# Folded layer-0 biases by TensorE, two weight loads fewer, and a new order of steps, in a two-layer graph attention kernel

## The chip, the cores and the metric

One Trainium2 chip, all 8 of its cores, two graphs on each core and no traffic between cores. The metric is device time in microseconds of the slowest core. A difference of 2% is 3.7 us here. The engines are called TensorE (PE; its weight loads PEld), VectorE (DVE), ScalarE (ACT), GpSimd (POOL) and SyncE (SP, which only issues DMAs here).

## The reference, cut to what matters

```python
# layer 0, x: [16, 512, 256], adj: [16, 512, 512]
q = x @ Wq + bq;  k = x @ Wk + bk
scores = where(adj == 0, -1e18, einsum('bod,bid->boi', q, k) / 16)
attn = where(adj == 0, 0, softmax(scores))
x = layernorm(x + einsum('boi,bie->boe', attn, x) @ Wc) * gamma + beta
# layer 1: 8 heads of 32
logits = einsum('bhqd,bhkd->bhqk', q1, k1) / sqrt(32) + log(clip(adj, 1e-8))
out = softmax(logits) @ v1, all heads, then @ Wo.T + bo
return layernorm(x + out) * gamma + beta
```

Layer 0 is computed folded. With A = Wq Wk^T the scores are x A x^T plus terms of the biases: Wk bq is added to x A (the "key bias"), Wq bk becomes an extra column of Wc (the "query bias", which only enters a bound on the row maximum), and bq . bk enters the same bound.

## The kernel before, in words

Each core takes two graphs, g = 0 and 1; 512 nodes are four tiles of 128 (t or k), 256 channels two chunks (c or e). Every engine runs its own in-order program. The list ORDER (lines 35 to 89) names the steps, as (g, step, indices), and each engine's `follow` (line 340) goes through the whole list and issues what it has to do for each step. So the order on each engine is the order in the list, also on SyncE and GpSimd, and a step that waits holds all that stands behind it on the same engine. There is no dynamic scheduling; semaphores join the engines. Four PSUM banks, MISC, are dealt out in turn to the steps of MISC_DRAIN (line 94): a step can be filled by TensorE when the step four places before it has been emptied by ScalarE or VectorE.

The steps near the change:

- fold (lines 458 to 463): A = Wq Wk^T from the transposed weights WQT and WKT, four fp32 matmuls of 256 columns, into the bank FOLD. "prepare folded": ScalarE rounds A to fp32r, A_high (680), VectorE writes the rest, A_low (807).
- "split" (694, 839, 1037): the same pair XTH and XTL from the transposed x, whose load is x_t (420). Of graph 0 VectorE makes XTL, of graph 1 GpSimd.
- "prepare bias": VectorE makes the two folded biases and bq . bk by five multiply-sums (817) of the untransposed weights with bias rows spread over the partitions, then floor_bias (820), then Wc_low (822, 824) after ScalarE's Wc_high (684, 685).
- "q0" (497; drained at 698 and 849): x A, for each chunk six fp32r matmuls of 512 columns. "u" (516, 727): x Wc by tiles, six matmuls of 258 columns. "bias" (861): ABSENT, a bf16 mask, from adj. "max0" (527, 529, 869): a row maximum. "floor" (732), "shift0" (875, 739), "scores0" (539 to 544, exponential at 744), "context0" (552, 883 to 891), "stats0" (897; inverse root on GpSimd at 1042 and 1044), "norm0" (902: xn, one tensor_scalar for each tile, 128x256), "transpose" (561, ScalarE at 753 and 754, VectorE's XNL at 855).
- "residual" (1055, 1058) on GpSimd: xn times gamma plus a row, in place, two operations of 128x1024. It waits for xn, for both transposes and for the spread rows. "clip" (865): adj clipped, in place.
- Layer 1: "q1", "k1" (497, 698, 849), "v" (585, 722); "max1" (597, 908) 16 row maxima for each group of four heads, "mrow1" (603, 913); "scores1" (618, exponential at 766, mask at 1067 on GpSimd or at 921 on VectorE), "values1" and "denominators1" (637), "reciprocal", "normalise", "project" (661), "output" and "norm1" (987) for graph 0, "centre" and "finish" for graph 1.
- SyncE issues the loads (428 to 443) and then, in list order, "q1" and "k1": twelve DMAs each that stack the heads (386), "mrow1": one (400), "ones_row": one (406), and the stores. scores1 waits for all of these of its graph.

Of the kernel before, what the change touches and what calls it, by code (L numbers as in the profile page):

```python
# [1123 lines left out]
```

## Time and profile before

| | us |
|---|---|
| median of 3 runs | 185.83 (185.31 to 189.15) |
| the profiled execution | 183.84 |
| its span (core 5, the slowest) | 181.9 |
| spans of all cores | 177.2 to 181.9 |
| busy, TensorE matmul | 151.3 (83%) |
| busy, VectorE | 128.6 (71%) |
| busy, ScalarE | 72.4 (40%) |
| busy, GpSimd | 84.1 (46%) |

The span goes from a core's first to its last instruction. All rows are of core 5 where no other core is named. Times in rows are microseconds from the span's start; a clock of 1.00 is TensorE's full 2.4 GHz, 0.50 is 1.2 GHz. In a name such as "PE misc L597" the number is the line of the kernel.

### The profile page before, as it was taken

To read this page: it belongs to the slowest core of one execution; us is meant where nothing else is said; L and a number is where in the kernel's file an instruction comes from. 1 tells how busy PE (TensorE), PEld (TensorE's weight loads), DVE (VectorE), ACT (ScalarE), POOL (GpSimd) and SP (SyncE) were. 2 spreads that over 40 slices of the span, in tenths; PEclk is the share of its full clock that TensorE was granted. 3 is DMA by queue.
4 is the path that set the end of the run, shared out by engine and by line. 5 is a ranking of instruction groups with operands and counts; after the bars stand their busy time and mean duration, and the time that the engine had idled before them with its cause. 6 is when DMAs were issued, how large, how long until landed. Compare 5 with 4: busy or idle time off the path is not lost.

```text
span 181.9 us, 2381 instructions; the slowest of 8 cores (177.2 to 181.9 us)
## 1 busy us (share of the span) xinstructions
PE 151.3 (83%) x812; PEld 88.7 (49%) x812; DVE 128.6 (71%) x269; ACT 72.4 (40%) x137; POOL 84.1 (46%) x54
## 2 busy tenths in 40 slices
PE   0766599999999899984899979999898997898720
PEld 0545377789776457762666227323222324431720
DVE  1066432297567879899667498858989888697784
ACT  2215243512744210153156626553469644551200
POOL 1000141194000000129938945989570887999360
PEclk9999969999999999999699999999999999999685
DMA  5899995000002444443124430444100000000113
GB/s 135 219 307 255 231 310 184 6 2 4 2 4 58 107 109 102 109 97 89 28 58 102 102 87 5 99 103 106 45 4 0 2 2 0 4 0 0 58 58 115
DMA packets 11467, 15.03 MB, mean 83 GB/s; under 512 B 2112, under 2 KB 6592, under 8 KB 11456
## 3 DMA queue, kind: packets, MB, share of 16 engines
q1 hardware_dynamic: 11456, 14.89, 31.0%
q8 instruction: 6, 0.10, 0.2%
q14 instruction: 5, 0.04, 0.1%
HBM read 7.48 MB, written 1.05 MB: 47 GB/s over the span
## 4 chain that ended last, share of the span: by engine, by line
PE 62%; DVE 14%; DMA 9%; ACT 6%; issue 4%; SPq 4%; DVEq 0%; ACTq 0%
PE scores L618 11%; PE misc L497 8%; PE misc L552 8%; DMA P<-x_t 8%; PE values L637 7%; PE denominators L637 7%; PE misc L539 5%; DVE mx L908 5%; PE misc L597 4%; PE misc L661 4%; DVE XNL L855 3%; ACT PR L766 2%; PE misc L516 2%; PE misc L585 2%; PE misc L527 1%
## 5 line engine op out<-in xcount | busy, mean ns | idle before, releaser
L1067 POOL TENSOR_TENSOR PR<-PR,ADJ 128x1024 f32<-128x1024 f32 x21 | 50.5, 2422 | 19.6 <-ACT PR L766 19.5
L908 DVE TENSOR_REDUCE mx<-misc 128x1 f32<-128x512 f32 x64 | 40.1, 679 | 8.0 <-PE misc L597 7.9
L766 ACT ACTIVATE PR<-scores 128x512 f32<-128x512 f32 x64 | 34.8, 597 | 23.9 <-PE scores L618 23.5
L618 PE MATMUL scores<-QS,KS 97*128 97x512 f32 x64 | 24.5, 451 | 2.7 <-ACT PR L766 2.1
L618 PEld LDWEIGHTS scores<-QS,KS 97*128 97x128 f32 x64 | 10.1, 187 | 22.7 <-ACT PR L766 16.0
L1042 POOL TENSOR_TENSOR ve<-mv,eps 128x2 f32<-128x2 f32 (+1 forms) x6 | 2.2, 372 | 34.9 <-DVE mv L897 33.6
L597 PE MATMUL misc<-K1H,Q1H 32*128 32x512 f32 x64 | 14.4, 495 | 3.8 <-DVE nm L913 3.2
L637 PE MATMUL denominators<-PR,ones 128*32 128x512 f32 x128 | 16.6, 600 | 0.3 <-DVE PR L921 0.3
L637 PE MATMUL values<-PR,V 128*32 128x512 f32 x128 | 16.6, 601 | 0.0
L921 DVE TENSOR_TENSOR PR<-PR,ADJ 128x1024 f32<-128x1024 f32 x11 | 14.6, 1353 | 1.1 <-ACT PR L766 1.1
L552 PE MATMUL misc<-U,P 128*128 128x257 f32 x64 | 14.9, 385 | 0.3 <-ACT P L744 0.3
L552 PEld LDWEIGHTS misc<-U,P 128*128 128x128 f32 x64 | 11.8, 189 | 2.9 <-ACT P L744 0.9
L1037 POOL TENSOR_TENSOR XTL<-P,XTH 128x512 fp32r<-128x512 f32 x2 | 2.5, 1280 | 20.7 <-ACT XTH L694 20.7
L597 PEld LDWEIGHTS misc<-K1H,Q1H 32*128 32x128 f32 x64 | 5.7, 181 | 12.2 <-issue 4.0
L698 ACT ACTIVATE Q1H<-misc,cols 128x512 fp32r<-128x512 f32 x4 | 2.8, 691 | 18.6 <-PE misc L497 18.5
L744 ACT ACTIVATE P<-misc 128x512 f32<-128x512 f32 x8 | 4.8, 599 | 12.4 <-PE misc L544 12.4
L461 PE MATMUL values<-PR 128*128 128x256 f32 x8 | 3.8, 653 | 5.8 <-DMA PR<-L_gnn_Wk 5.8
L869 DVE TENSOR_REDUCE bounds<-misc 128x1 f32<-128x512 f32 x8 | 5.3, 686 | 4.1 <-PE misc L529 4.0
L855 DVE TENSOR_TENSOR XNL<-X,XNH 128x512 fp32r<-128x512 f32 x4 | 6.6, 1681 | 2.1 <-ACT X L754 1.9
L527 PE MATMUL misc<-XTH,Q0H 128*128 128x512 f32 x16 | 6.2, 472 | 2.1 <-ACT U L727 1.8
L539 PE MATMUL misc<-Q0H,XTH 128*128 128x512 f32 x16 | 7.3, 453 | 0.4 <-ACT P L744 0.3
L637 PEld LDWEIGHTS denominators<-PR,ones 128*32 128x32 f32 x128 | 3.1, 108 | 7.5 <-issue 6.0
(137 smaller groups left out, 279.9 us busy)
## 6 DMA issues: line engine op xcount, KB each, us to landing
ADJ<-adj_t SPq DMA_DIRECT2D x2, 1024.0 KB, 14.4
KS<-K1H SPq DMA_DIRECT2D x32, 64.0 KB, 2.0
QS<-Q1H SPq DMA_DIRECT2D x32, 64.0 KB, 2.0
P<-x_t SPq DMA_DIRECT2D x2, 512.0 KB, 10.0
X<-x SPq DMA_DIRECT2D x2, 512.0 KB, 15.0
KS<-K1L SPq DMA_DIRECT2D x16, 64.0 KB, 2.0
QS<-Q1L SPq DMA_DIRECT2D x16, 64.0 KB, 2.0
out<-X SPq DMA_DIRECT2D x4, 256.0 KB, 2.2
```

The costliest lines, as they stand in the source:

```text
L497: mm = pe.matmul(bank[:], w[:, k, P * c:P * (c + 1)], s[:, k, :], start=(n == 0), stop=(n == len(terms) - 1))
L527: pe.matmul(bank[:], Q0H[g][:, c, quarter(t)], XTH[g][:, c, :], start=(c == 0), stop=False)
L539: pe.matmul(bank[:], kk[g][:, c, quarter(k)], qq[g][:, c, :], start=(n == 0), stop=False)
L552: mm = pe.matmul(bank[:, 0:D + 1], P0[g][:, k, quarter(t)], U[g][:, k, 0:D + 1], start=(k == 0), stop=(k == T - 1))
L597: pe.matmul(bank[:], Q1H[part, group, quarter(t)], K1H[part, group, :], start=True, stop=True).then_inc(misc_filled, 1)
L618: pe.matmul(ST[n][:], KS[g][:, h, quarter(k)], QS[g][:, h, :], start=True, stop=True).then_inc(scores_filled, 1)
L637: mm = pe.matmul(bank[DK * h:DK * (h + 1), :], w, PR[quad % WEIGHT_BUFFERS][:, h, :], start=(k == 0), stop=(k == T - 1))
L766: act.activation(PR[quad % WEIGHT_BUFFERS][:, h, :], ST[n][:], ACT.Exp, scale=SCALE1).then_inc(exp_done, 1)
L855: dve.tensor_tensor(XNL[g][:, c, :], X1T[g][:, c, :], XNH[g][:, c, :].bitcast(F32), ALU.subtract).then_inc(rows_split[g], 1)
L908: dve.tensor_reduce(mx1[g][:, group, h, t:t + 1], misc_bank(g, "max1", group, n)[:], AX.X, ALU.max, negate=True).then_inc(misc_drained["dv ...
L921: dve.tensor_tensor(w, w, clipped, ALU.mult).then_inc(masked_dve, 1)
L1067: pool.tensor_tensor(w, w, clipped, ALU.mult).then_inc(masked_pool, 1)
```

## The change

The two folded biases and bq . bk are made by TensorE: ten fp32 matmuls with a single moving column (or, for bq . bk, with bq widened to 128 columns as the weight), right after the fold and from the weights it has already loaded. VectorE copies the result at the start of "prepare folded", ahead of A_low. The loads of bias_rows and of the two untransposed weights go; bq and bk come with the small tensor cols (5 rows become 7), whose load is now the first. The list ORDER is another one from end to end.

```diff
-COLS = ("L1_gnn_bq", "L1_gnn_bk", "L1_gnn_bv", "L0_gnn_gamma", "L0_gnn_beta")
+COLS = ("L1_gnn_bq", "L1_gnn_bk", "L1_gnn_bv", "L0_gnn_gamma", "L0_gnn_beta", "L0_gnn_bq", "L0_gnn_bk")
...
# SyncE
+            sp.dma_start(cols[:], channel_cols).then_inc(cols_loaded, DMA)
             for w, src in ((WQT, wq0_t), (WKT, wk0_t)):
                 sp.dma_start(w, src.rearrange("(c p) e -> p c e", p=P)).then_inc(folded_loaded, DMA)
             load_xt(0)
-            sp.dma_start(bias0, bias_rows.broadcast_to([P, len(BIAS_ROWS), D])).then_inc(bias_loaded, DMA)
-            for w, src in zip(raw_weights[:2], (wq0, wk0)):
-                sp.dma_start(w, src.rearrange("(c p) e -> p c e", p=P)).then_inc(natural_loaded, DMA)
             sp.dma_start(raw_weights[RAW_C0], wc0.rearrange("(c p) e -> p c e", p=P)).then_inc(first_loaded, DMA)
             load_adj(0)
-            sp.dma_start(cols[:], channel_cols).then_inc(cols_loaded, DMA)
             load_xt(1)
...
# TensorE, after the fold
+            pe.wait_ge(cols_loaded, DMA)
+            for n, (weights, bias) in enumerate(((WKT, BQ0), (WQT, BK0))):
+                for c in range(C):
+                    for e in range(C):
+                        pe.matmul(BIASES0[:, C * n + c:C * n + c + 1], weights[:, e, P * c:P * (c + 1)],
+                                  cols[:, bias, e:e + 1], start=(e == 0), stop=(e == C - 1))
+            pe.wait_ge(bq_widened, C)
+            for e in range(C):
+                product = pe.matmul(BIAS_PRODUCT, bq_wide[:, e, :], cols[:, BK0, e:e + 1],
+                                    start=(e == 0), stop=(e == C - 1))
+            product.then_inc(biases_multiplied, 1)
...
# VectorE, before masked_bf
+            dve.wait_ge(consts_set, CONSTS)
+            dve.wait_ge(cols_loaded, DMA)
+            for e in range(C):
+                dve.tensor_scalar(bq_wide[:, e, :], ones[:], cols[:, BQ0, e:e + 1], None,
+                                  ALU.mult).then_inc(bq_widened, 1)
...
                 if part == "folded":
+                    dve.wait_ge(biases_multiplied, 1)
+                    dve.tensor_copy(biases0[:], BIASES0).then_inc(bias_summed, 1)
+                    dve.tensor_scalar(floor_bias[:], BIAS_PRODUCT, MAX_FLOOR, None, ALU.subtract).then_inc(bias_summed, 1)
                     dve.wait_ge(weight_high, 1)
...
                 elif part == "bias":
-                    dve.wait_ge(bias_loaded, DMA)
-                    dve.wait_ge(natural_loaded, NATURAL_LOADS * DMA)
...
-                        dve.scalar_tensor_tensor(out=terms, in0=left, scalar=1.0, in1=right, op0=ALU.mult,
-                                                 op1=ALU.mult, accum_out=total).then_inc(bias_summed, 1)
-                    dve.wait_ge(bias_summed, 2 * C + 1)
-                    dve.tensor_scalar(floor_bias[:], bias_product[:], MAX_FLOOR, None, ALU.subtract)
+                    dve.wait_ge(bias_summed, 2)
```

Of the list, the pieces that the prediction speaks of (each "-" line is the old stretch, each "+" line the new one; "m n" stands for (0, 'max1', group, n), the rest as in the list):

```diff
-(0,split,0) (0,split,1) (0,prepare,folded) (0,prepare,bias) (0,q0,0) (0,q0,1) (0,u,0) (0,u,1) (0,bias) (1,split,0) (0,u,2) (0,u,3) (1,split,1) (0,max0,0) (0,max0,1) (0,ones_row) ... (0,floor) (0,shift0)
+(0,prepare,folded) (0,split,0) (0,split,1) (0,prepare,bias) (0,q0,0) (0,q0,1) (0,bias) (0,u,0) (0,u,1) (1,split,0) (0,u,2) (1,split,1) (0,u,3) (0,floor) (0,max0,0) ... (0,shift0)
...
-(0,norm0) (1,u,0..3) (0,transpose,0) (1,max0,0) (0,transpose,1) ... (1,shift0) (0,k1,0) (1,clip) (0,k1,1) (0,q1,0) (1,scores0,0) (1,scores0,1) ... (0,clip)
+(0,norm0) (1,u,0..2) (0,clip) (1,u,3) (0,transpose,0) (1,max0,0) (0,transpose,1) ... (1,shift0) (0,q1,0) (0,k1,0) (1,scores0,0) (1,scores0,1) ... (1,clip) ... (0,k1,1) ... (1,scores0,3) (0,ones_row)
...
-(1,stats0) m14 m15 (1,residual) (0,q1,1) (0,v,0) (1,norm0) m0 m1 m2 (1,transpose,0) (0,residual) (1,transpose,1) (0,v,1) (0,mrow1,0) m3 m4 m5 m6 (1,q1,0) (1,k1,0) m7 m8 (0,scores1,0,0)
+(1,stats0) (0,residual) m14 m15 (0,q1,1) (1,residual) (1,norm0) (0,mrow1,0) (1,ones_row) m0 m1 m2 (1,transpose,0) (1,transpose,1) (0,v,0) (0,v,1) m3 m4 m5 (1,q1,0) m6 m7 (0,scores1,0,0) (1,k1,0)
...
-(1,mask,1,0) (1,mask,1,1) (1,mask,2,0) (1,ones_row) (0,reciprocal,1,0) (1,scores1,1,1)
```

The masks that VectorE takes from GpSimd are the same eleven in both lists.

## Rows read from the trace of the kernel before

**Rows 1.** The spans of two of the cores, with their mean granted clock.
```profile
core 3: 179.5 us, clock 0.966
core 5: 181.9 us, clock 0.957
```

**Rows 2.** The page: TensorE's busy tenths and granted clock in 40 slices.
```profile
PE   0766599999999899984899979999898997898720
...
PEclk9999969999999999999699999999999999999685
```

**Rows 3.** Timeline of TensorE, front (start, us, engine, line, operation, count, [idle before]).
```profile
5.76 3.78 PE L461 MATMUL values<-PR 128*128 128x256 f32 x8 [5.76 <-DMA PR<-L_gnn_Wk]
11.14 0.70 PE L497 MATMUL misc<-XTH,A_high 128*128 128x512 f32 x2 [1.60 <-DVE A_low L807]
...
13.51 0.61 PE L497 MATMUL misc<-XTL,A_high 128*128 128x512 f32 x2
...
22.34 0.73 PE L527 MATMUL misc<-XTH,Q0H 128*128 128x512 f32 x2 [1.77 <-ACT U L727]
...
26.94 0.39 PE L539 MATMUL misc<-Q0H,XTH 128*128 128x512 f32 x1
```

**Rows 4.** The chain that ended last, in order of time (start, us, what).
```profile
7.61 13.77 DMA P<-x_t
...
81.47 5.26 DVE XNL L855 x2
```

**Rows 5.** Windows: us, busy of the five engines, clock, DMA share, GB/s.
```profile
12.00:16.00 4.00, 2.56 (x13) 1.85 (x12) 3.22 (x14) 1.88 (x4) 0.00 (x0) 1.00 0.99 280
```

**Rows 6.** Timeline of TensorE on core 3, front.
```profile
11.36 1.19 PE L497 MATMUL misc<-XTH,A_high 128*128 128x512 f32 x2 [1.97 <-DVE A_low L807]
...
16.62 0.63 PE L516 MATMUL misc<-Wc_high,XTH 128*128 128x258 f32 x2
...
24.21 0.39 PE L539 MATMUL misc<-Q0H,XTH 128*128 128x512 f32 x1
```

**Rows 7.** Timeline of TensorE around the hole.
```profile
86.98 0.50 PE L597 MATMUL misc<-K1H,Q1H 32*128 32x512 f32 x1 [3.19 <-DVE nm L913]
87.67 0.99 PE L497 MATMUL misc<-XNH,Wq_high 128*128 128x512 f32 x2 [0.19 <-DVE mx L908]
...
92.61 0.73 PE L618 MATMUL scores<-QS,KS 97*128 97x512 f32 x2
```

**Rows 8.** Timelines of GpSimd and VectorE, 76 to 84 us.
```profile
76.80 1.01 POOL L1044 TENSOR_TENSOR rstd<-ve,minus_half 128x4 f32<-128x4 f32 x1
81.04 2.40 POOL L1055 TENSOR_TENSOR xn<-xn,spread 128x1024 f32<-128x1024 f32 x1 [3.23 <-PE misc L561]
...
78.18 1.38 DVE L902 TENSOR_SCALAR xn<-X,mv,rstd 128x256 f32<-128x256 f32 x4
```

**Rows 9.** Timeline of SyncE's DMA issues, front.
```profile
2.76 0.43 SPq L433 DMA_DIRECT2D PR<-L_gnn_Wq_natural  x1
```

**Rows 10.** Timeline of VectorE, front.
```profile
13.95 0.15 DVE L820 TENSOR_SCALAR floor_bias<-bias_product 128x1 f32<-128x1 f32 x1
```

**Rows 11.** Fold's load (min/median/max ns), and timeline rows of two fp32 matmul steps.
```profile
L461 PEld LDWEIGHTS values<-PR x8: 285/337/337, 5.8 to 8.5; 128*128 128x128 f32 x8
...
34.34 1.03 PE L473 MATMUL denominators<-PR 128*128 128x256 f32 x4
...
47.92 0.61 PE L561 MATMUL misc<-ident,xn 128*128 128x128 f32 x4
```

**Rows 12.** Timeline of VectorE at graph 0's first XNL.
```profile
48.89 0.69 DVE L855 TENSOR_TENSOR XNL<-X,XNH 128x512 fp32r<-128x512 f32 x1 [1.90 <-ACT X L754]
```

**Rows 13.** norm1's tensor_scalar (ns; 162.8 to 163.3), and GpSimd's timeline there.
```profile
L987 DVE TENSOR_SCALAR X<-X,mv,rstd x2: 404/1412/2419, 162.8 to 163.3; 128x256 f32<-128x256 f32 x2
...
163.17 2.38 POOL L1067 TENSOR_TENSOR PR<-PR,ADJ 128x1024 f32<-128x1024 f32 x1
```

**Rows 14.** Timeline of TensorE, where scores1 of graph 1 starts.
```profile
130.95 0.70 PE L618 MATMUL scores<-QS,KS 97*128 97x512 f32 x2 [0.64 <-DMA KS<-ones_r]
```

More of the change, by code:

```diff
@@ L35 @@
 ORDER = [
-    (0, 'split', 0), (0, 'split', 1), (0, 'prepare', 'folded'), (0, 'prepare', 'bias'), (0, 'q0', 0), (0, 'q0', 1),
[28 rows of a table removed]
-    (0, 'reciprocal', 0, 2), (0, 'reciprocal', 0, 3), (1, 'max1', 1, 6), (1, 'max1', 1, 7), (0, 'normalise', 0),
[4 rows of a table removed]
-    (0, 'low_output', 0), (1, 'mask', 1, 0), (1, 'mask', 1, 1), (1, 'mask', 2, 0), (1, 'ones_row'),
[3 rows of a table removed]
-    (0, 'reciprocal', 1, 2), (0, 'reciprocal', 1, 3), (0, 'high_output', 1), (0, 'normalise', 1),
-    (1, 'scores1', 4, 1), (1, 'mask', 3, 0), (1, 'mask', 4, 0), (1, 'values1', 1), (0, 'low_output', 1),
@@ L76 @@
-    (1, 'reciprocal', 0, 0), (1, 'reciprocal', 0, 1), (1, 'denominators1', 2), (1, 'denominators1', 3),
-    (1, 'scores1', 5, 0), (0, 'project', 0), (0, 'project', 1), (1, 'scores1', 5, 1), (0, 'stats1', 0),
-    (1, 'values1', 2), (1, 'scores1', 6, 0), (0, 'project', 2), (0, 'project', 3), (1, 'sums_v', 0),
-    (1, 'values1', 3), (1, 'scores1', 6, 1), (1, 'scores1', 7, 0), (1, 'high_output', 0), (1, 'values1', 4),
-    (0, 'stats1', 1), (0, 'stats1', 2), (0, 'stats1', 3), (1, 'denominators1', 4), (1, 'reciprocal', 0, 2),
@@ L81 @@
-    (1, 'reciprocal', 0, 3), (1, 'normalise', 0), (1, 'scores1', 7, 1), (1, 'mask', 6, 1), (1, 'mask', 7, 0),
-    (1, 'denominators1', 5), (1, 'low_output', 0), (1, 'values1', 5), (1, 'values1', 6), (0, 'output', 0),
-    (1, 'sums_v', 1), (0, 'norm1', 0), (0, 'norm1', 1), (0, 'output', 1), (0, 'norm1', 2), (1, 'denominators1', 6),
-    (1, 'denominators1', 7), (1, 'part', 0), (1, 'values1', 7), (1, 'part', 1), (1, 'low', 0), (1, 'part', 2),
+    (0, 'prepare', 'folded'), (0, 'split', 0), (0, 'split', 1), (0, 'prepare', 'bias'), (0, 'q0', 0), (0, 'q0', 1),
[32 rows of a table added]
@@ new lines @@
+    (1, 'mask', 0, 1), (1, 'mask', 1, 0), (1, 'mask', 1, 1), (0, 'reciprocal', 1, 0), (0, 'reciprocal', 1, 1),
[3 rows of a table added]
+    (0, 'normalise', 1), (1, 'values1', 0), (1, 'mask', 2, 0), (1, 'mask', 3, 0), (1, 'mask', 4, 0),
+    (0, 'high_output', 1), (1, 'scores1', 4, 0), (1, 'values1', 1), (1, 'scores1', 4, 1), (1, 'denominators1', 2),
+    (1, 'scores1', 5, 0), (1, 'values1', 2), (0, 'low_output', 1), (1, 'denominators1', 3), (1, 'scores1', 5, 1),
+    (0, 'project', 0), (0, 'project', 1), (0, 'stats1', 0), (1, 'scores1', 6, 0), (1, 'reciprocal', 0, 0),
@@ new lines @@
+    (0, 'project', 2), (0, 'project', 3), (1, 'scores1', 6, 1), (1, 'reciprocal', 0, 1), (1, 'reciprocal', 0, 2),
+    (1, 'reciprocal', 0, 3), (0, 'stats1', 1), (1, 'values1', 3), (0, 'stats1', 2), (0, 'stats1', 3),
+    (1, 'sums_v', 0), (1, 'mask', 6, 1), (1, 'normalise', 0), (1, 'scores1', 7, 0), (1, 'mask', 7, 0),
+    (1, 'scores1', 7, 1), (1, 'high_output', 0), (0, 'output', 0), (0, 'output', 1), (1, 'denominators1', 4),
+    (0, 'norm1', 0), (1, 'sums_v', 1), (1, 'values1', 4), (0, 'norm1', 1), (0, 'norm1', 2), (1, 'values1', 5),
@@ L85 @@
+    (1, 'values1', 6), (1, 'denominators1', 5), (1, 'denominators1', 6), (1, 'low_output', 0),
+    (1, 'denominators1', 7), (1, 'values1', 7), (1, 'part', 0), (1, 'part', 1), (1, 'low', 0), (1, 'part', 2),
     (1, 'low', 1), (1, 'part', 3), (1, 'low', 2), (0, 'norm1', 3), (1, 'low', 3), (1, 'project', 0),
@@ L185, in two_layer_graph_attention @@
         A0, Wc0, Wq1, Wk1, Wv1, Wo1 = split_weights
-        RAW_Q0, RAW_K0, RAW_C0 = range(3)
+        RAW_C0 = 2
         cols = sb("cols", [P, len(COLS), C])
-        BQ1, BK1, BV1, G0, B0 = range(len(COLS))
-        key_bias = sb("key_bias", [P, C, 1])
-        query_bias = sb("query_bias", [P, C, 1])
-        bias_product = sb("bias_product", [P, 1])
+        BQ1, BK1, BV1, G0, B0, BQ0, BK0 = range(len(COLS))
+        biases0 = sb("biases0", [P, 2 * C])
+        key_bias, query_bias = (biases0[:, C * n:C * (n + 1)].unsqueeze(2) for n in range(2))
         spread = sb("spread", [P, len(ROWS), D])
@@ L252, in two_layer_graph_attention @@
         WQT, WKT = (PR[3][:, n, :].rearrange("p (c e) -> p c e", c=C) for n in range(2))
-        bias0 = PR[3][:, 2, :].rearrange("p (v e) -> p v e", v=len(BIAS_ROWS))
-        BIAS_Q0, BIAS_K0 = range(len(BIAS_ROWS))
-        bias_terms = [flat[:, D * (n + 1):D * (n + 2)] for n in range(2 * C + 1)]
+        bq_wide = PR[3][:, 2, 0:C * P].rearrange("p (c q) -> p c q", q=P)
         MISC = [ps(f"misc{n}", [P, N]) for n in range(MISC_BANKS)]
@@ L270, in two_layer_graph_attention @@
         rows_added = sem("rows_added")
-        bias_loaded = sem("bias_loaded")
-        natural_loaded = sem("natural_loaded")
+        bq_widened = sem("bq_widened")
+        biases_multiplied = sem("biases_multiplied")
         bias_summed = sem("bias_summed")
@@ L333, in two_layer_graph_attention @@
         part_low = sem("part_low")
[L335 removed]
+        FOLDED_LOADS, REST_LOADS = 2, 4
         CONSTS = 8
@@ L809, in prepare @@
                 elif part == "bias":
-                    dve.wait_ge(bias_loaded, DMA)
-                    dve.wait_ge(natural_loaded, NATURAL_LOADS * DMA)
-                    bq, bk = bias0[:, BIAS_Q0, :], bias0[:, BIAS_K0, :]
-                    sums = [(raw_weights[RAW_K0][:, c, :], bq, key_bias[:, c, :]) for c in range(C)]
-                    sums += [(raw_weights[RAW_Q0][:, c, :], bk, query_bias[:, c, :]) for c in range(C)]
-                    for terms, (left, right, total) in zip(bias_terms, sums + [(bq, bk, bias_product[:])]):
-                        dve.scalar_tensor_tensor(out=terms, in0=left, scalar=1.0, in1=right, op0=ALU.mult,
-                                                 op1=ALU.mult, accum_out=total).then_inc(bias_summed, 1)
-                    dve.wait_ge(bias_summed, 2 * C + 1)
-                    dve.tensor_scalar(floor_bias[:], bias_product[:], MAX_FLOOR, None, ALU.subtract)
+                    dve.wait_ge(bias_summed, 2)
                     dve.wait_ge(weight_high, 2)
```

6 lines of the change are left out of this document (3 added, 3 removed), and 70 rows, old and new, of the table ORDER.

## The prediction

> **What bounds the kernel now.** I read the spans of the cores first: the time is that of core 5, 181.9 us, while core 3, for the same work, needs 179.5 us [rows 1]. The profiled execution took 183.84 us, so 1.94 us lie around the span; the median of the runs shown, 185.83 us, is 1.99 us above it. I work out a difference in the profiled execution and add it to the median.
>
> Then the forty slices of 4.55 us: TensorE has an 8 or a 9 in most from 27 us on, with a 4 at 82 to 86 us and, at 86 to 91, a granted clock of 6 tenths; the only other such clock is at 23 to 27 us [rows 2]. So time is made or lost in two places: the front, up to the first scores0 matmul, and the hole after 82 us.
>
> The front, in the timeline of TensorE: the fold starts at 5.76 us, q0 at 11.14 when A_low is there, and max0 is stopped until 22.34 because its bank waits for ScalarE's copy of U; scores0 starts at 26.94 [rows 3]. ScalarE stood before the cast of the second graph's x_t, which the chain of waits names: 13.77 us, to 21.38 [rows 4]. The clock then falls to the lower level, 1.2 GHz. Core 3 has no such stop, but its q0, twelve matmuls, takes 5.26 us (11.36 to 16.62); from there u, max0 and q0 of graph 1 take 7.6 us, and it reaches scores0 at 24.21, 2.7 us ahead of core 5 [rows 6]. Its span is 2.4 us shorter: the spread of the cores comes from the front.
>
> The hole: VectorE's two XNL subtractions last 5.26 us [rows 4] where the shortest takes 0.69, beside GpSimd's four residual operations, the first at 81.04 for 2.40 us [rows 8, 12]. TensorE idles 3.19 us, then q1 and k1 run at the lower clock from 87.67, and scores1 starts at 92.61 [rows 7].
>
> **The change part by part.**
> *Loads.* Gone are bias_rows and two weights, 256 KB each in SBUF, 0.79 MB, all issued ahead of Wc, adj and the second x_t. The queue moves 280 GB/s there [rows 5], so what is behind lands about 2.8 us earlier; the low end is their three issue slots of 0.43 us, 1.3 us [rows 9]. The second x_t then lands near 18.6 us, before its cast can hold a bank: the stop of 1.77 us and the lower clock behind it, with some 1.9 us lost, go. Gone too are VectorE's five multiply-sums, which end before floor_bias at 13.95 us [rows 10]: they ran beside q0 and held Wc's split, which core 5's fast q0 waited for and core 3's slow one did not.
>
> *cols first.* One issue slot of 0.45 us ahead of the two weights: the fold starts at 6.2 us (bounds 0 and +1 us: I see no row with so small a load first) and ends at 10.0, its 3.78 us unchanged.
>
> *The added matmuls.* Ten fp32 matmuls, which the records show as pairs: 20 loads of 128 columns and 20 matmuls of one column, between the fold and A_low. No row shows a one-column matmul. Below: four transposes of 128 fp32 columns take 0.61 us, the last one's 0.28 in it, so 0.11 apart [rows 11]. Above: the fold's own weight load of 0.337 us, if nothing overlaps. The fold's matmuls stand 0.47 us apart, 3.78 over 8, against 1.03 over 4 for the same shape at 34 us [rows 3, 11]: the fold runs at the lower level, whatever its clock record says. At that level 0.11 becomes 0.22; I take 0.16, the mean of both levels as I don't know when the clock rises: 3.2 us (2.2 to 6.7). "folded" on VectorE now waits for all of them: two tiny operations of 0.15 us as floor_bias [rows 10], A_low as before 0.69, and 0.2 for hand-overs, 1.2 us. ScalarE's A_high is covered by the added matmuls (0.6 us if they were not there). q0 starts at 10.0 + 3.2 + 1.2 = 14.4 us. The splits moved behind "folded" cost nothing: XTH and XTL are made while q0's first matmuls run (0.7 us if not). Widening bq is two operations in VectorE's idle start.
> The Trainium skill, page "TensorE: Matmul & The Clock Gate", section "LDWEIGHTS (loading the stationary operand)", has a load cost its columns over 1.2 GHz, 107 ns: 20 of them would be an estimated 2.1 us and the whole 1.1 us less than mine. No run here shows a stream of bare loads.
>
> *From there.* q0 4.4 us, between 2.98 (core 5, 11.14 to 14.12 [rows 3]) and 5.26 and nearer to the slow end, since all cores but this one ran it slow at least in part after a like pause; then 7.6 us as on core 3, with Wc split by then: scores0 at 26.4 against 26.94, so -0.5 us on the slowest core. Cores like core 3 lose up to 2 us but don't pass it. Ends: 2.2 us and a fast q0 give 24.0, -3.0; 6.7 us and a slow q0 give +3.8.
>
> *The middle of the reordering.* TensorE's work is the same; what counts is who waits. On GpSimd the residual of graph 0 now stands ahead of that of graph 1. It needs nothing late, so it starts as soon as the inverse root is written, 76.80 + 1.01 = 77.8 us on the old clock; norm0 of graph 1 on VectorE comes at 78.2 [rows 8]. The same form of tensor_scalar (L987) takes 0.40 us alone and 2.42 where it starts 0.1 us into a GpSimd operation of 2.38 [rows 13]. The engines alternate, as in the hole: the first xn ends at 80.6, the second at 83.4, all four at 84.1 instead of 79.5. Queued behind them on VectorE are the mrow copy and three maxima, and TensorE has no v in reserve, as both v now stand behind the transposes: it idles from 79.0 to 84.3. XNL of graph 1 then meets the second residual, as it did before, and q1 of graph 1 starts at 91.7 instead of 87.67. Counted to one set of finished work (both v of graph 0, nine maxima, q1 and k1 of graph 1): TensorE has 10.9 us of it from 76.5, idles 6.6 and loses 1.7 to the lower clock, 95.7 against 92.61: +3.1. The ends are -2.7 (norm0 is not held up, below) and +5 (one more GpSimd operation of 2.4 us falls into it).
> *SyncE* has one more issue ahead of mrow, the row of ones, about half a microsecond like the slots above. scores1, which waits for mrow, is 3 us later than before, so it is covered; without that cover it costs itself.
> *Clip of graph 0*, 1.2 us, moves to where VectorE waited 1.9 us for ScalarE's X ahead of the first XNL, at 48.9 us [rows 12]; 1.2 us if that cover is gone.
>
> *Second half.* The ones row of graph 1 is issued long before use, so scores1's wait of 0.64 us at 130.95 goes [rows 14]: -0.6. The masks are split as before. The rest shuffles steps among idle pieces of 0.2 to 1.2 us; I take it at zero, between -1.5 and +1.5.
>
> **Sum.** -0.5 + 3.1 - 0.6 = +2.0 us: 185.8 for the profiled execution, 187.8 for the median. Two per cent, 3.7 us, is about what a measurement of this kernel can tell from no change.
>
> **Rivals.**
> *A, the reordering works: faster.* The place is norm0 of graph 1. If the residual does not hold up this tensor_scalar, xn is there at 79.6, transposes, v and maxima fill TensorE, XNL ends at 86.5 with one GpSimd operation between, and idle plus clock loss are 3.1 us instead of 5.8: -2.7. With -0.5 and -0.6 that is -3.8: 182.0. For it: norm0 never met GpSimd before, and its four rows sum to 1.38 us; against: L987, the same form, did meet it. It decides from the point where xn ends before 80 us.
> The Trainium skill, page "SBUF — State Buffer", section "Who interferes with whom", speaks against A: VectorE and GpSimd hold one shared port pair for a whole instruction, in tensor_scalar's two-port mode and with two SBUF inputs; the 2.42 us of L987 agrees.
> *B, the added matmuls are dear: slower.* 0.337 us each and q0 slow throughout: +3.8 + 3.1 - 0.6 = +6.3, 192.1. For it: the fold runs at the lower level, and single columns leave the array almost idle. Against: loads overlap the matmuls elsewhere.
> *C, the front wins more.* 0.11 us each, q0 fast: -3.0 + 3.1 - 0.6 = -0.5, 185.3.
> *D, the loads don't do what they should.* The small pieces of cols hold the weights a further 1 us, and the second x_t lands no earlier than 21.4; q0 being later, it is not missed: +1.0 on the forecast, 188.8.
>
> **How the numbers follow.** Forecast 0.40, A 0.20, B 0.15, C 0.15, D 0.10. The likeliest gives 187.8, its own range being 185.5 to 190.5. To hold 8 in 10 the range reaches near A and towards B: 182.6 to 191.2. Faster by over 2% (under 182.1): half of A and a little of C, 0.12. Slower by over 2% (over 189.5): most of B and some of the forecast and D, 0.24. Between: 0.64.
>
> **What would show it.** Right: cols landed by 3 us; short TensorE records from 10 to 13 us and q0 near 14.4; max0 without a stop; xn of graph 1 in two pieces of over 2 us beside GpSimd's L1055 and L1058; TensorE idle some 5 us from 79, and q1 of graph 1 near 91. Wrong: four xn in under 2 us while GpSimd runs; the added matmuls under 1.5 or over 5 us; a new hole after 100 us.

## The result, and the profile after

The changed kernel takes 186.03 us (median of 12 runs, 185.21 to 186.64), the kernel before 185.01 beside it; the ratio is 1.0131 [1.0086, 1.0176], 1.3% slower. All ratios here are of fast executions alone, because some executions of every kernel fall into a slower state: so a ratio is not the quotient of the medians, and in the table below the stages are left blank where the profiled execution was a slow one. On the 185.83 us that the prediction started from the ratio is +2.4 us [1.6, 3.3]; +2.0 was forecast, and a median of 187.8, which the measured median, 186.03, does not reach. The sum came out, but by luck: none of its three terms did, being off by +2.5, -1.1 and -1.7 us, and these errors cancelled. The profiled execution took 185.97 us with a span of 183.4.

The spans of two cores, for [rows 1]: now core 1 is the slowest, and core 5, on which I had reckoned, is the fastest.

```profile
core 1: 183.4 us, clock 0.960
...
core 5: 179.2 us, clock 0.947
```

The page's forty slices (of 4.58 us), for [rows 2].

```profile
PE   0497999999999999924979997999998999896720
...
PEclk9999999999999999996699999999999999999785
```

The 6, 6 and 5 and the clock of 6 at the front are gone. The hole is deeper: a 2 and a 4 from 78 us on, where a single 4 stood.

The front, TensorE on core 1, to be laid beside [rows 3 and 6]: start, us, what, and in brackets the idle time before it and what ended it.

```profile
7.02 3.78 PE L455 MATMUL values<-PR 128*128 128x256 f32 x8 [7.02 <-DMA PR<-L_gnn_Wk]
10.60 3.41 PE L462 MATMUL denominators<-cols,PR 128*128 128x1 f32 x16
13.87 0.99 PE L466 MATMUL denominators<-cols,PR 128*128 128x1 f32 x4
15.98 1.19 PE L502 MATMUL misc<-XTH,A_high 128*128 128x512 f32 x2 [1.12 <-DVE A_low L820]
...
21.24 0.63 PE L521 MATMUL misc<-Wc_high,XTH 128*128 128x258 f32 x2
...
28.96 0.39 PE L544 MATMUL misc<-Q0H,XTH 128*128 128x512 f32 x1
```

The same on core 3. It made the added matmuls in about half the time, as cores 4 and 5 did; I call its price for them the cheap one, and that of core 1 and the four other cores the dear one.

```profile
10.63 1.84 PE L462 MATMUL denominators<-cols,PR 128*128 128x1 f32 x16
12.33 0.58 PE L466 MATMUL denominators<-cols,PR 128*128 128x1 f32 x4
14.04 1.19 PE L502 MATMUL misc<-XTH,A_high 128*128 128x512 f32 x2 [1.12 <-DVE A_low L820]
```

From the fold's start to q0 there is no stop but the one for A_low, and max0 no longer waits: the second x_t came in time. But everything is late.

The hole on core 1, for [rows 7, 8]: TensorE.

```profile
85.23 1.97 PE L566 MATMUL misc<-ident,xn 128*128 128x128 f32 x8 [4.76 <-DVE nm L917]
...
93.14 0.73 PE L502 MATMUL misc<-XNH,Wq_high 128*128 128x512 f32 x2 [1.21 <-DVE XNL L859]
...
95.16 0.74 PE L623 MATMUL scores<-QS,KS 97*128 97x512 f32 x2
```

GpSimd there, the residual of graph 0 and then that of graph 1:

```profile
79.43 2.35 POOL L1059 TENSOR_TENSOR xn<-xn,spread 128x1024 f32<-128x1024 f32 x1
81.85 2.34 POOL L1062 TENSOR_TENSOR xn<-xn,spread 128x1024 f32<-128x1024 f32 x1
87.38 2.38 POOL L1059 TENSOR_TENSOR xn<-xn,spread 128x1024 f32<-128x1024 f32 x1 [3.19 <-PE misc L566]
89.83 2.70 POOL L1062 TENSOR_TENSOR xn<-xn,spread 128x1024 f32<-128x1024 f32 x1
```

VectorE there:

```profile
79.83 5.15 DVE L906 TENSOR_SCALAR xn<-X,mv,rstd 128x256 f32<-128x256 f32 x4
...
87.87 5.22 DVE L859 TENSOR_TENSOR XNL<-X,XNH 128x512 fp32r<-128x512 f32 x2 [0.90 <-ACT X L759]
```

The residual of graph 0 and the four xn run side by side for 5.15 us instead of 1.38 [rows 8], TensorE stands for 4.76, and then the second pair of GpSimd and the two XNL meet as they did before [rows 4]. From 96 us to the projections TensorE has fewer pieces of idle time than before; that is taken up below.

So that a change in the front isn't mixed with one behind it, I take from each profile, as means over the 8 cores, the start of the fold and of scores0 on TensorE, the time from there to its first scores1 matmul, and from there to the end of the span. Each ratio is against the kernel before, timed beside that kernel.

| | ratio to before, 95% | median, us | fold | scores0 | scores0 to scores1 | scores1 to end |
|---|---|---|---|---|---|---|
| before | 1 | | 4.91 | 24.38 | 65.98 | 89.07 |
| after | 1.0131 [1.0086, 1.0176] | 186.03 | 6.69 | 27.04 | 66.16 | 88.62 |
| old_biases_new_order | 0.9878 [0.9813, 0.9944] | 181.81 | 5.02 | 24.54 | 66.23 | 87.27 |
| new_biases_old_order | 1.0177 [1.0115, 1.0239] | 187.32 | 6.85 | 27.45 | 66.38 | 88.98 |
| old_second_half | 1.0187 [1.0120, 1.0253] | 188.04 | 6.70 | 26.34 | 66.17 | 91.36 |
| residual0_early | 1.0190 [1.0112, 1.0267] | 187.44 | 6.73 | 26.56 | 67.34 | 87.93 |
| residual1_after_xnl | 0.9968 [0.9928, 1.0008] | 183.33 | 6.80 | 27.20 | 64.68 | 88.50 |
| both_residuals_timed | 0.9834 [0.9765, 0.9904] | 181.10 | 6.56 | 26.12 | 62.41 | 87.77 |
| cols_third | 1.0027 [0.9985, 1.0069] | 183.95 | 4.97 | 24.90 | 66.16 | 88.64 |
| a_low_first | 1.0041 [1.0004, 1.0077] | 184.33 | 6.85 | 25.14 | 66.16 | 88.50 |
| combined | 0.9667 [0.9610, 0.9725] | 179.10 | 5.39 | 22.94 | 62.08 | 88.03 |
| combined_biases_behind_q0 | 0.9860 [0.9806, 0.9914] | 182.75 | | | | |
| old_biases_residuals_timed | 0.9722 [0.9638, 0.9805] | 178.74 | | | | |
| the same again | 0.9636 [0.9577, 0.9694] | 178.51 | 4.94 | 24.52 | 62.03 | 88.19 |

The time is that of the slowest core, so means tell where time goes, and the ratio what it is worth. The scores0 column has chance in it. Six of these kernels have the same loads, added matmuls and copies in the front (after, new_biases_old_order, old_second_half, residual0_early, residual1_after_xnl and both_residuals_timed), and it gives 26.12 to 27.45: it is low where few cores of the profiled execution paid the dear price (two or three of eight at 26.34 and 26.12) and high where many did (five at 27.04, six at 27.20 and 27.45). At the first scores1 the new order has one chunk of k1 of graph 1 and one maximum less behind it, about 1.8 us of TensorE (in the changed kernel a chunk of q1 of the same size takes 1.5 us from 76.65, and a max1 matmul takes 0.25): to the same set of work, after has 66.16 + 1.8 against 65.98, so +2.0 us, and 88.62 - 1.8 against 89.07, so -2.3.

### The profile page after: what moved, and what is told of

It reads as the page before. It is cut to its first block, busy times and chain, and to the rows that moved or that the text cites. A ratio compares the mean times of both kernels' runs of the same rounds, so it can differ in the third digit from the quotient of the medians.

```text
span 183.4 us, 2412 instructions; the slowest of 8 cores (179.2 to 183.4 us)
## 1 busy us (share of the span) xinstructions
PE 153.3 (84%) x832; PEld 94.5 (52%) x832; DVE 133.0 (72%) x262; ACT 72.7 (40%) x137; POOL 84.2 (46%) x54
## 3 DMA queue, kind: packets, MB, share of 16 engines
HBM read 6.69 MB, written 1.05 MB: 42 GB/s over the span
## 4 chain that ended last, share of the span: by engine, by line
PE 68%; DVE 15%; POOL 5%; issue 4%; DMA 3%; ACT 3%; SPq 0%; DVEq 0%; ACTq 0%; POOLq 0%
PE misc L502 10%; PE scores L623 9%; PE misc L557 8%; PE denominators L642 6%; PE misc L544 6%; PE values L642 5%; PE misc L602 4%; DVE mx L912 4%; PE misc L666 3%; PE misc L521 3%; DVE XNL L859 3%; DMA PR<-L_gnn_Wk 3%; DVE xn L906 3%; POOL PR L1071 3%; PE values L455 2%
## 5 line engine op out<-in xcount | busy, mean ns | idle before, releaser
L1071 POOL TENSOR_TENSOR PR<-PR,ADJ 128x1024 f32<-128x1024 f32 x21 | 51.2, 2460 | 19.1 <-ACT PR L771 19.1
L1046 POOL TENSOR_TENSOR ve<-mv,eps 128x2 f32<-128x2 f32 (+1 forms) x6 | 2.8, 464 | 34.0 <-DVE mv L901 33.2
L642 PE MATMUL values<-PR,V 128*32 128x512 f32 x128 | 16.1, 598 | 0.0
L925 DVE TENSOR_TENSOR PR<-PR,ADJ 128x1024 f32<-128x1024 f32 x11 | 15.9, 1470 | 0.0
L602 PE MATMUL misc<-K1H,Q1H 32*128 32x512 f32 x64 | 12.5, 494 | 0.8 <-DVE mx L912 0.4
L602 PEld LDWEIGHTS misc<-K1H,Q1H 32*128 32x128 f32 x64 | 4.9, 181 | 10.2 <-DVE mx L912 4.9
L817 DVE COPY biases<-denominators 128x4 f32<-128x4 f32 x1 | 0.2, 160 | 11.2 <-PE denominators L466 11.2
L853 DVE SCALAR_TENSOR_TENSOR Q0L<-misc,biases,Q0H 128x512 fp32r<-128x512 f32 x4 | 3.0, 752 | 6.1 <-ACT Q0H L703 6.1
L566 PE MATMUL misc<-ident,xn 128*128 128x128 f32 x16 | 3.4, 355 | 4.8 <-DVE nm L917 4.8
L703 ACT ACTIVATE Q0H<-misc,biases 128x512 fp32r<-128x512 f32 x4 | 2.7, 683 | 11.5 <-PE misc L502 11.5
```

The costliest lines, as they stand in the source:

```text
L602: pe.matmul(bank[:], Q1H[part, group, quarter(t)], K1H[part, group, :], start=True, stop=True).then_inc(misc_filled, 1)
L642: mm = pe.matmul(bank[DK * h:DK * (h + 1), :], w, PR[quad % WEIGHT_BUFFERS][:, h, :], start=(k == 0), stop=(k == T - 1))
L925: dve.tensor_tensor(w, w, clipped, ALU.mult).then_inc(masked_dve, 1)
L1071: pool.tensor_tensor(w, w, clipped, ALU.mult).then_inc(masked_pool, 1)
```

## The experiments

**The two halves of the change, apart.** old_biases_new_order is the kernel before with the new list; new_biases_old_order is the changed kernel with the old list.

```diff
-ORDER = [(0, 'split', 0), (0, 'split', 1), (0, 'prepare', 'folded'), (0, 'prepare', 'bias'),
+ORDER = [(0, 'prepare', 'folded'), (0, 'split', 0), (0, 'split', 1), (0, 'prepare', 'bias'),
...
```

That is old_biases_new_order; the other one has the signs turned round. Both compute the same as their originals.

> The kernel before with the changed kernel's list of steps only: VectorE still makes the biases from untransposed weights, all loads as before. Theory 1 (the loss is in the front: later weights and the added matmuls; the new order costs 2 to 3 us at norm0 of graph 1 and gives as much back after 95 us): scores0 starts at about 24.4 us in the mean of the cores as before, four norm0 rows of graph 1 still take about 5 us beside the residual of graph 0, time from scores0 to the end about 155 us as before, ratio to the kernel before 0.995 to 1.005. Rival (the order is what costs): 1.010 to 1.016, with the front as before.

> The changed kernel with the list of steps of before: biases by TensorE and fewer loads alone. Theory 1: fold at about 6.7 us in the mean against 4.9, scores0 at about 27 us against 24.4, norm0 rows 0.4 us each, from scores0 to the end 155 us; ratio 1.010 to 1.016. Rival (the order is what costs): 0.995 to 1.003.

The new order alone makes the kernel faster by 1.2%, more than either expectation had, and the biases on TensorE alone make it slower by 1.8%, a little more than expected. Multiplied, the two halves give 1.005 where the whole change gives 1.013; with intervals of 0.9% and 0.5% this can be noise, and whether the new order is worth less beside the new biases stays open. The biases cost only in the front: in the two kernels that have them scores0 starts 2.7 and 3.1 us later, and behind it the stages of the kernel with the old list differ from before by 0.4 and 0.1 us. With the old list norm0 and XNL of graph 1 are as before (core 1):

```profile
78.84 1.37 DVE L907 TENSOR_SCALAR xn<-X,mv,rstd 128x256 f32<-128x256 f32 x4
...
82.11 5.25 DVE L860 TENSOR_TENSOR XNL<-X,XNH 128x512 fp32r<-128x512 f32 x2
```

**The front: cols.** cols_third issues the small load behind the two weights.

```diff
-            sp.dma_start(cols[:], channel_cols).then_inc(cols_loaded, DMA)
             for w, src in ((WQT, wq0_t), (WKT, wk0_t)):
                 sp.dma_start(w, src.rearrange("(c p) e -> p c e", p=P)).then_inc(folded_loaded, DMA)
+            sp.dma_start(cols[:], channel_cols).then_inc(cols_loaded, DMA)
             load_xt(0)
```

> The changed kernel with the load of cols issued third, behind the two weights, instead of first. Theory 3 (cols in front holds the weights by more than its issue slot): the fold starts at 4.8 to 5.3 us in the mean of the cores instead of 6.7, scores0 1.3 to 1.8 us earlier, ratio to before 1.002 to 1.007. Rival (what now stands directly behind the weights in the queue delays them, or the cores' common load): fold still at 6.3 us or later, less than 0.5 us gained, ratio 1.010 to 1.014.

The fold starts at 4.97 us in the mean as before the change, against 6.69, and the kernel is 1.0% faster than the changed one. The issue slot explains 0.45 us of the 1.78. On core 1 the fold starts at 5.56 here, against 7.02. For the rest, the answer on DMAs of the first 30 us on core 1 (the first line is GB/s in 40 slices of 0.75 us, the second KB and us from issue to landing), first in the changed kernel:

```profile
GB/s 0 0 10 91 218 182 172 325 228 324 191 240 317 311 300 328 358 340 354 322 225 208 212 344 287 279 351 270 270 231 284 369 391 295 182 123 15 0 0 0
...
cols<-channel_cols SPq DMA_DIRECT2D x1, 7.0 KB, 2.2
```

then in cols_third:

```profile
GB/s 0 0 4 243 341 81 181 244 218 269 205 231 332 300 300 317 310 336 317 246 258 315 332 347 276 285 302 235 266 264 280 344 310 324 169 104 33 23 3 0
...
cols<-channel_cols SPq DMA_DIRECT2D x1, 7.0 KB, 4.0
```

From 2.25 to 3 us the queue moves 91 GB/s instead of 243 and in the next slice 218 instead of 341: 0.2 MB less in those two slices. In the slice behind them it is the other way round (182 and 81), and by 5.25 us 0.13 MB are missing, an estimated 0.5 us at the 280 GB/s of [rows 5]; part of that is the later issue itself. So these lines explain about a third of the 1.46 us by which this core's fold starts earlier. That the small load in first place costs 1.72 us in the mean is shown by the run; how it holds the weights beyond its slot is open. TensorE wants cols only behind the fold, and it has landed long before in either place.

**The front: the copies ahead of A_low.** a_low_first has VectorE copy the biases in "prepare bias", behind A_low.

```diff
                 if part == "folded":
-                    dve.wait_ge(biases_multiplied, 1)
-                    dve.tensor_copy(biases0[:], BIASES0).then_inc(bias_summed, 1)
-                    dve.tensor_scalar(floor_bias[:], BIAS_PRODUCT, MAX_FLOOR, None, ALU.subtract).then_inc(bias_summed, 1)
...
                 elif part == "bias":
+                    dve.wait_ge(biases_multiplied, 1)
+                    dve.tensor_copy(biases0[:], BIASES0).then_inc(bias_summed, 1)
+                    dve.tensor_scalar(floor_bias[:], BIAS_PRODUCT, MAX_FLOOR, None, ALU.subtract).then_inc(bias_summed, 1)
```

> The changed kernel, with VectorE making A_low before it waits for the added matmuls; the two bias copies come after the splits. Theory 3: A_low is ready beside the added matmuls, q0 starts 0.1 us behind them instead of 1.1, so q0 1.0 us earlier and the ratio 0.4 to 0.6% lower, 1.007 to 1.010. Rival (it only moves the pause, q0 then waits for XTL or the clock falls otherwise): ratio 1.011 to 1.015.

TensorE on core 1:

```profile
9.63 3.41 PE L462 MATMUL denominators<-cols,PR 128*128 128x1 f32 x16
12.90 0.99 PE L466 MATMUL denominators<-cols,PR 128*128 128x1 f32 x4
13.76 1.20 PE L502 MATMUL misc<-XTH,A_high 128*128 128x512 f32 x2
```

On core 1 the stop of 1.12 us for A_low is gone: A_low is made beside the added matmuls, and from their start to q0 it takes 4.13 us instead of 5.38. The ratio falls by 0.9%, where 0.4 to 0.6% was expected. In the profiles scores0 comes 1.9 us earlier in the mean, but only about 1.25 of that is this stop: three cores made the added matmuls at the dear price here and five in the changed kernel, which by 2 us for each of them is another 0.5 us of the mean, by chance.

**The middle.** residual0_early moves one step in the list, so that GpSimd would be done before norm0 of graph 1.

```diff
-    (0, 'ones_row'), (0, 'max1', 0, 7),
+    (0, 'ones_row'), (0, 'residual'), (0, 'max1', 0, 7),
...
-    (1, 'stats0'), (0, 'residual'), (0, 'max1', 0, 14),
+    (1, 'stats0'), (0, 'max1', 0, 14),
```

> The changed kernel, GpSimd's residual of graph 0 moved ahead in the list to max1 number 7 of graph 0, where VectorE does only maxima from PSUM. Theory 2 (norm0 of graph 1 is held up by that residual and the hold-up reaches the end): the four norm0 rows take about 1.4 us in all instead of 5.15, transposes of graph 1 start some 4 us earlier after scores0, q1 of graph 1 2.5 to 4 us earlier, ratio to before 0.988 to 1.000, that is 2.5 to 4 us under the changed kernel. Rival (the hold-up is absorbed later by VectorE or GpSimd): norm0 fast but the time from scores0 to the end falls by under 1 us, ratio 1.008 to 1.014.

GpSimd on core 5:

```profile
47.73 2.36 POOL L1059 TENSOR_TENSOR xn<-xn,spread 128x1024 f32<-128x1024 f32 x1 [3.13 <-PE misc L566]
50.16 2.69 POOL L1062 TENSOR_TENSOR xn<-xn,spread 128x1024 f32<-128x1024 f32 x1
```

VectorE on the same core:

```profile
47.92 2.72 DVE L859 TENSOR_TENSOR XNL<-X,XNH 128x512 fp32r<-128x512 f32 x1 [0.77 <-ACT X L759]
51.16 2.24 DVE L859 TENSOR_TENSOR XNL<-X,XNH 128x512 fp32r<-128x512 f32 x1
...
82.75 1.37 DVE L906 TENSOR_SCALAR xn<-X,mv,rstd 128x256 f32<-128x256 f32 x4
```

A miss in its placing, and the more telling for it. A place in the list is a place in the queue and not a time: GpSimd had nothing else to do, so it ran the residual at once, at 47.7 instead of 79.4, and met the XNL of graph 0. norm0 of graph 1 takes 1.37 us again, as it should where GpSimd is silent, but the two XNL of graph 0 take 2.72 and 2.24 us instead of 0.69 each, and scores1 comes 1.2 us later after scores0 than in the changed kernel. The ratio, 1.0190, can't be told from the changed kernel's.

residual1_after_xnl has each residual wait until both XNL of its graph are written (for graph 0 that is long past):

```diff
                 wait_filled(pool, g, "transpose", 1)
+                pool.wait_ge(rows_split[g], C)
```

both_residuals_timed has that wait for graph 1, and for graph 0 the early place of residual0_early with a wait that makes a time of it:

```diff
                 wait_filled(pool, g, "transpose", 1)
+                if g == 0:
+                    wait_drained(pool, g, "k1", 1)
+                else:
+                    pool.wait_ge(rows_split[g], C)
```

> The changed kernel, with one more wait: GpSimd starts each graph's residual only after VectorE has written both XNL of that graph. Residual of graph 0 still stands before norm0 of graph 1. Theory 2: norm0 stays at about 5 us, the two XNL take 1.4 us instead of 5.2, q1 of graph 1 starts 2.5 to 3.8 us earlier, ratio 0.990 to 1.002. Rival: q1 earlier, but GpSimd's residual of graph 1 runs into the first masks and the end gains under 1 us, ratio 1.008 to 1.014.

> The changed kernel with both residuals of GpSimd held away from VectorE's two-input and tensor_scalar work: that of graph 0 waits for k1 of graph 0, chunk 1, and so runs beside maxima from PSUM; that of graph 1 waits for graph 1's XNL. Theory 4 (list position alone did not move the first residual to where it was wanted, it ran at once and met XNL of graph 0; the hold-up itself is what costs): XNL of graph 0 0.69 us each, norm0 of graph 1 1.4 us in all, XNL of graph 1 1.4 us, TensorE's pause ahead of the transposes about 1 us instead of 4.8, from scores0 to the end 151.5 us or less against 154.8; ratio 0.975 to 0.988. Rival (SyncE's stacks or VectorE become the bound, so only the XNL part pays): 152.9 us or more, ratio 0.993 to 1.000 as with residual 1 behind XNL alone.

With the wait for graph 1 alone, VectorE on core 7: xn is held as ever, the two XNL are free.

```profile
78.53 5.15 DVE L906 TENSOR_SCALAR xn<-X,mv,rstd 128x256 f32<-128x256 f32 x4
...
86.57 0.69 DVE L859 TENSOR_TENSOR XNL<-X,XNH 128x512 fp32r<-128x512 f32 x1 [0.90 <-ACT X L759]
```

With both, on core 4, GpSimd's first residual:

```profile
65.31 2.36 POOL L1063 TENSOR_TENSOR xn<-xn,spread 128x1024 f32<-128x1024 f32 x1 [18.69 <-DVE K1L L853]
```

VectorE:

```profile
78.85 1.37 DVE L906 TENSOR_SCALAR xn<-X,mv,rstd 128x256 f32<-128x256 f32 x4
...
82.64 0.69 DVE L859 TENSOR_TENSOR XNL<-X,XNH 128x512 fp32r<-128x512 f32 x1 [0.43 <-ACT X L759]
```

TensorE:

```profile
80.47 1.53 PE L566 MATMUL misc<-ident,xn 128*128 128x128 f32 x8 [0.98 <-DVE nm L917]
...
90.53 0.70 PE L623 MATMUL scores<-QS,KS 97*128 97x512 f32 x2 [1.52 <-issue]
```

Nothing of xn and XNL is held any more. The hole of 4.76 us is one of 0.98, scores0 to scores1 takes 62.4 us instead of 66.2, and the kernel is 3% faster than the changed one. GpSimd stood idle for 18.69 us before it: the residual costs nothing at the right time. What now stands ahead of scores1, 1.52 us that no releaser explains, was not tested.

**The second half.** old_second_half has the new list up to scores1(0,0) of graph 0, and the rest in the order of the old list; the row of ones of graph 1 keeps its early place.

```diff
-(1,k1,0) (1,v,0) (0,scores1,0,1) m8 m9 m10 (1,max1,0,0) m11 (0,scores1,1,0) ...
+(1,k1,0) m8 (1,v,0) m9 m10 m11 (0,scores1,0,1) (1,v,1) (1,max1,0,0) (1,max1,0,1) (0,scores1,1,0) ...
```

> The changed kernel with the new list up to and with scores1(0,0) of graph 0, and what is left in the order of the old list (the row of ones of graph 1 stays early). Theory (the new second half gives back what front and middle lose): from the first scores1 to the end it takes 1.2 to 2.5 us longer than in the changed kernel, TensorE's idle pieces between 100 and 151 us rise from 2.6 towards 4 us, ratio to the kernel before 1.020 to 1.027 instead of 1.013. Rival (the new second half is worth no more than the row of ones, 0.6 us, which this kernel keeps; what came back was made up in the middle, where the work stands in another order): first scores1 to the end as in the changed kernel within 0.5 us, ratio 1.010 to 1.016.

From scores1 to the end it takes 91.36 us against 88.62: the new second half is worth 2.7 us. Between the first scores1 and graph 0's first projection, the window on the slowest core (us; busy PE, PEld, DVE, ACT, POOL; clock, DMA share, GB/s), in the changed kernel:

```profile
95.16:153.63 58.47, 55.61 (x330) 22.95 (x329) 51.02 (x74) 35.39 (x66) 41.96 (x18) 1.00 0.23 55
```

and in this one:

```profile
94.44:155.13 60.69, 56.45 (x321) 22.89 (x319) 49.81 (x75) 34.77 (x64) 40.90 (x17) 1.00 0.22 53
```

The stretch is 2.2 us longer. TensorE is idle for 58.47 - 55.61 = 2.9 us in the one and for 4.2 in the other, which is 1.4 of it, and 0.8 is busy time; another 0.5 us of these cores' difference lies behind the projection. The timed executions agree: over them the mean core takes 2.4 us longer (184.1 against 181.7), while the slowest core's time, the ratio, rises by only 0.6% (1.0187, where 1.020 to 1.027 was expected) and its interval overlaps the changed kernel's. Four of TensorE's rows of old_second_half where it is idle:

```profile
124.51 0.99 PE L852 MATMUL scores<-QS,KS 97*128 97x512 f32 x2 [0.35 <-ACT PR L1000]
...
134.79 0.70 PE L852 MATMUL scores<-QS,KS 97*128 97x512 f32 x2 [0.55 <-DMA QS<-nm]
...
143.11 0.99 PE L852 MATMUL scores<-QS,KS 97*128 97x512 f32 x2 [0.54 <-ACT PR L1000]
...
155.13 0.48 PE L895 MATMUL misc<-Wo_high,OTH 128*128 128x256 f32 x2 [1.10 <-issue]
```

These are the pieces of the kernel before, to a tenth, and the second is that of [rows 14]: 0.64 there, named after the row of ones, and still 0.55 with the row long in place, now named after mrow. The kernel before has eight pieces of over 0.2 us in this stretch, the changed one four (0.44, 1.36, 0.53 and 0.31).

**Together.** combined has cols third, A_low first and both residuals timed. combined_biases_behind_q0 has also the added matmuls between the two chunks of q0. old_biases_residuals_timed, run twice (the second time as old_biases_residuals_again), is old_biases_new_order with both residuals timed.

```diff
             def q0(g, c):
...
+                if g == 0 and c == 1:
+                    make_biases()
```

Here make_biases holds the added matmuls, taken from behind the fold.

> The changed kernel with four moves together: cols loaded third, the bias copies of VectorE behind A_low, residual of graph 0 early but held to k1's drain, residual of graph 1 held to the XNL of its graph. Theory (front loses to cols in front and to the copies ahead of A_low, middle to the residuals, and the gains add): fold at 5.0 us in the mean of the cores instead of 6.7, q0 of graph 0 within 0.3 us of the last added matmul, scores0 at 23.0 to 23.7 in the mean instead of 27.0, scores0 to the end 150.2 instead of 154.8; ratio to the kernel before 0.955 to 0.970. Rival (what the front gains is waited for again at adj or at the mask): scores0 at 24.5 or later, ratio 0.972 to 0.984, no better than both residuals timed alone.

> As combined, with the added matmuls on TensorE between the two chunks of q0 of graph 0. Theory (they are small work in VectorE's way to A_low no longer; ScalarE drains q0's first chunk beside them): q0 starts 1.6 to 2.0 us after the fold's end, at about 10.5, the added matmuls take 2.0 to 4.3 us, scores0 is 0.5 to 1.5 us earlier than in combined, ratio 0.950 to 0.965. Rival (they only change places with q0 and TensorE idles for A_low where they stood before): scores0 as in combined or later, ratio within 0.003 of combined.

> The kernel before with the new list of steps and the two waits of the run both_residuals_timed. Theory 4: front as in the kernel before (scores0 near 24.5 us), then 151.5 us or less to the end; ratio 0.962 to 0.978, the fastest so far. Rival: 0.982 to 0.988, no better than the new list with the old biases.

> The kernel before (biases by VectorE, its loads) with the new list and both residuals held, once more, beside the two combined kernels on the same chip: it tells whether making the biases on TensorE is worth anything once its two costs in the front are gone. If the front of combined is the better one, this is 0.5 to 1.5% behind combined, ratio 0.968 to 0.978; rival (the loads saved and VectorE's work saved give nothing, the added matmuls cost): equal to combined or better by up to 1%.

TensorE on core 1 of combined:

```profile
8.20 1.84 PE L462 MATMUL denominators<-cols,PR 128*128 128x1 f32 x16
9.91 0.58 PE L466 MATMUL denominators<-cols,PR 128*128 128x1 f32 x4
10.35 0.71 PE L502 MATMUL misc<-XTH,A_high 128*128 128x512 f32 x2
```

The gains add up: combined is 4.6% faster than the changed kernel, where cols_third, a_low_first and both_residuals_timed gave 1.0, 0.9 and 2.9 alone. It has scores0 at 22.94 us, 62.1 from there to scores1, and is 3.3% faster than before. Yet the old biases with the same residuals are as fast (0.9636 beside it, intervals overlapping). Over the executions that the two ratios use, the mean core is 0.4 us faster in combined (173.8 against 174.2) and the slowest 0.5 us slower (176.9 against 176.4), though the front of the profiled execution is 1.6 us shorter in the mean. That front was a lucky one: only core 0 made its added matmuls at the dear price (3.28 us). It reached scores0 at 24.55 and was the slowest with 177.2 us; core 1 needed 170.7. So the biases on TensorE, their two costs removed, bring nothing that this measurement shows.

Moving the added matmuls behind q0's first chunk makes it 2% worse. TensorE on core 5:

```profile
9.85 0.70 PE L491 MATMUL misc<-XTH,A_high 128*128 128x512 f32 x2 [1.60 <-DVE A_low L822]
...
12.72 1.84 PE L501 MATMUL denominators<-cols,PR 128*128 128x1 f32 x16
...
17.00 0.52 PE L526 MATMUL misc<-Wc_high,XTH 128*128 128x258 f32 x2 [1.99 <-DVE Wc_low L833]
```

My theory fell, and so did the rival's equal time. All eight cores made the added matmuls at the cheap price here (1.70 to 1.87 us for 16), and still it is slower. Behind the fold the added matmuls stand in TensorE's wait for A_low, which is there anyway (1.60 us); behind q0 that wait is back and a second one, of 1.99 us, is added, since Wc's split waits for the biases.

## Why the prediction was right, and where it was wrong

The direction, slower by about 2 us, was right, and so was the wait that makes the middle slower. That the number was met is luck, as the three terms show.

**The front: wrong, by 2.5 us, in the step "Cores like core 3 lose up to 2 us but don't pass it".** Forecast -0.5 on the slowest core; measured 28.96 against 26.94 [rows 3], +2.0, and +2.65 in the mean; new_biases_old_order, which has only this part of the change, is 1.8% slower, 3.3 us. For core 5 itself the step was right in sign (25.02, -1.9, its stop for x_t gone) but no other core had such a stop to lose, as core 3 shows [rows 6]: core 1 went from 22.66 to 28.96. Nor is the slowest core a fixed one: in the twelve timed executions of the changed kernel each of the eight was the slowest at least once. By terms, against core 1: cols, fold at 7.02 instead of 6.2 (the slot was priced, what the small load holds beyond it was left to rival D); the added matmuls 4.26 us (10.60 to 14.86) instead of 3.2; VectorE's part 1.12, forecast 1.2; q0 5.26 instead of 4.4; from there 7.7, forecast 7.6. The first, the matmuls and q0 make +0.8, +1.1 and +0.9, and the fold gives 0.2 back. What I had named as uncertain came out dearer than forecast each time, and I had looked at two cores of eight. The loads did more than I had them do: the second x_t landed 11.2 us after its issue at 3.69, near 15 us instead of 18.6, but no step waited for it.

**The added matmuls** come at two prices: 16 pairs take 1.70 us from start to start on core 3 and 3.27 on core 1, 0.106 and 0.204 each. The ratio, 1.9, is about that of the two levels of TensorE's clock, though the record shows 1.00 for both (rows at the end); that it is the clock is my reading, not shown. Over the nine kernels with these matmuls behind the fold every core took 1.70 to 2.15 us or 3.27 to 3.28, and none a time between. My 0.16 was the mean of both levels. In eight of the nine the slowest core was one at the dear price. The Trainium skill, page "TensorE: Matmul & The Clock Gate", section "LDWEIGHTS (loading the stationary operand)", has a load cost its columns over 1.2 GHz, an estimated 107 ns for 128 columns. The trace agrees with it on core 3, and shows nearly twice that on core 1.

**The middle: right in its mechanism, less in its size.** norm0 of graph 1 was held by the residual, 5.15 us (5.9 forecast) instead of 1.38, TensorE idled (4.76, forecast 5.3), XNL met the second residual again. It costs 2.0 us where 3.1 was forecast. both_residuals_timed shows the cause: with the meetings gone, 3.8 us come back. Of these 1.5 belong to XNL, whose meeting the kernel before had too (residual1_after_xnl: 64.68 instead of 66.16), and 2.3 to norm0, which is what the new order had added. Rival A fell. Its price was off as well: by the sum that gave +3.1, idle time and clock loss before are 92.61 - 76.5 - 10.9 = 5.2 us and not 5.8, so A was -2.1. The Trainium skill, page "SBUF — State Buffer", section "Who interferes with whom", says that the two engines' shared port pair is an exclusive lock. The trace agrees: on core 1 the first xn ends at 81.92, 0.14 us behind GpSimd's first operation, the second at 84.34, 0.15 us behind its second, and the other two take 0.4 us each.

**The second half: right in sign, wrong in size and in cause.** Forecast -0.6, for the row of ones; measured -2.3, and 2.7 by old_second_half. The step that failed is "The rest shuffles steps among idle pieces of 0.2 to 1.2 us; I take it at zero". The wait that I had put down to the row of ones stays at 0.55 us with the row early: behind the DMA named in [rows 14] stood another, nearly as late. Which of the moved steps save the 1.4 us of idle time, and why 0.8 us of busy time goes too, was not tested.

**The sum.** +2.0 on the slowest core, with the means +2.0 and -2.3 of the other two stages, makes +1.7, to which 1.5 of span answer (183.4 against 181.9); +2.65, +2.0 and -2.3 in the mean make +2.4, as the mean span has it (181.8 against 179.4). The forecast's +2.0 was met by too good a front against too dear a middle and too poor a second half. Of the rivals, two had a part of the front: D's small load did hold the weights, but D's late x_t did not come; B's slow q0 came on core 1, with the added matmuls at 0.2 us each, not 0.337. C's fast q0 came on no core of this execution.

## What to carry to other kernels

Where a program's time is that of its slowest core, work out a step for each kind of core that the profile shows, and price the work at the pace of the worst. A step on an idle engine has no time of its own: give it a wait that puts it where its neighbour on the shared ports is silent, since its place in a list only says what it comes after. Before a wait goes into the sum as a gain, look for what would have ended it next.
